# Graph network with two residual norms: the gate of the second stage's bulk loads waits for another semaphore

**Profile.** How to read it: one execution, slowest core, us unless ns; L and a number is a source line. 1 busy time by engine, 2 the same in 40 slices (tenths; PEclk the granted TensorE clock), 3 DMA queues, 4 the chain that set the end, 5 groups by cost and what they waited for, 6 DMA issues and landing times. The chain is left out here.

```text
span 3092.6 us, 50612 instructions
## 1 busy us (share of the span) xinstructions
PE 1542.6 (50%) x14858; PEld 1228.2 (40%) x14858; DVE 1966.4 (64%) x5367; ACT 936.7 (30%) x2650; POOL 2346.9 (76%) x1623
## 2 busy tenths in 40 slices
PE   1243333333233333333248787887777877788200
PEld 1133333333222222232236565655555665566100
DVE  2254444444778878887737676676766676667766
ACT  0000000000233323332224444444444444444432
POOL 0478888888888878888867778777777777777644
PEclk8555555555555655555568888898988889889655
DMA  9869988754999999999966666666777777777699
GB/s 382 294 150 197 196 189 189 178 80 63 228 265 269 265 275 268 266 267 283 270 183 169 185 186 187 187 188 181 194 200 203 208 196 194 204 205 193 207 341 341
DMA packets 537993, 674.63 MB, mean 218 GB/s; under 512 B 193630, under 2 KB 409838, under 8 KB 525450
## 3 DMA queue, kind: packets, MB, share of 16 engines
q1 hardware_dynamic: 337468, 520.07, 51.1%
q0 software_dynamic: 187680, 102.54, 25.6%
q10 hardware_dynamic: 12802, 51.56, 4.1%
HBM read 355.24 MB, written 318.75 MB: 218 GB/s over the span
## 5 line engine op out<-in xcount | busy, mean ns | idle before, releaser
L519 POOL DMA_INDIRECT acc<-pay,targets x391 | 632.1, 1617 | 169.8 <-issue 149.0
L555 POOL DMA_INDIRECT edge_rows<-table,gidx x391 | 389.0, 995 | 126.6 <-issue 117.1
L519 POOL DMA_INDIRECT table<-pay,targets x263 | 409.6, 1558 | 85.9 <-issue 79.2
L519 POOL DMA_INDIRECT table<-held,targetd x263 | 409.1, 1555 | 81.0 <-issue 71.8
L817 PE MATMUL pair<-parts,sames 128*128 128x64 bf16 x5856 | 273.8, 216 | 323.6 <-issue 252.0
L817 PEld LDWEIGHTS pair<-parts,sames 128*128 128x128 bf16 x5856 | 253.7, 114 | 358.3 <-issue 344.2
L808 PE MATMUL pair<-ident,cols 128*128 128x128 f32 x391 | 106.1, 425 | 572.0 <-ACT cols L608 572.0
L871 PE MATMUL pair<-xaT,w 128*128 128x512 f32 x588 | 352.4, 685 | 0.7 <-ACT xaT L669 0.7
L881 PE MATMUL pair<-w2c,hT 128*128 128x64 f32 x2350 | 334.3, 292 | 1.8 <-ACT hT L677 1.7
L881 PEld LDWEIGHTS pair<-w2c,hT 128*128 128x128 f32 x2350 | 328.3, 216 | 4.1 <-ACT hT L677 2.6
L808 PEld LDWEIGHTS pair<-ident,cols 128*128 128x128 f32 x391 | 68.2, 213 | 585.9 <-ACT cols L608 454.2
(11 more groups left out here) (112 smaller groups left out, 3511.3 us busy)
## 6 DMA issues: line engine op xcount, KB each, us to landing
node_rows<-table SPq DMA_DIRECT2D x97, 1280.0 KB, 6.3
table<-node_rows SPq DMA_DIRECT2D x97, 768.0 KB
table<-held SPq DMA_DIRECT2D x24, 2112.0 KB, 9.8
same_kept<-sames SPq DMA_DIRECT2D x97, 320.0 KB, 4.9
sames<-same_kept SPq DMA_DIRECT2D x97, 320.0 KB
early_s<-held ACTq DMA_DIRECT2D x1, 25344.0 KB, 68.2
acc<-held SPq DMA_DIRECT2D x22, 1152.0 KB
node_rows<-in_x SPq DMA_DIRECT2D x97, 256.0 KB, 2.8
```

The costliest lines, as they stand in the source:

```text
L519: nc.gpsimd.indirect_dma_start(dest[:, :], bass.IndirectOffsetOnAxis(ap=target[c][off % 4][:, g:g + 1], axis=0), pay[c][off % 4][:, g * F: ...
L555: nc.gpsimd.indirect_dma_start(xg[off % 4][0:n, g * ROW:(g + 1) * ROW], None, table[:, :], bass.IndirectOffsetOnAxis(ap=gidx[off % 4][0:n, ...
```

**Starting point.**

| what | value |
|---|---|
| time, median of 3 runs | 3094.88 us (3094.6 to 3104.51) |
| the profiled execution | 3094.39 us, its span 3092.6 us |
| busy: GpSimd, VectorE, TensorE, ScalarE | 2346.9, 1966.4, 1542.6, 936.7 us |
| bulk load of node rows | 97 of 1280.0 KB, 6.3 us to landing |
| load of `same_kept` and store of `x1` in a step | 320.0 KB and 256.0 KB |
| DMA share from 2200 to 2600 us | 0.73, 201 GB/s |

**Computes.**

```python
# first layer: edge rows are added to both ends, then a two-layer MLP on every node
agg = zeros.at[src].add(edge_attr_64).at[dst].add(edge_attr_64)
h = relu(concat([x, agg], 1) @ W1 + b1)
x = layernorm(x + h @ W2 + b2)
# second layer: a message per edge from the row of its dst, added up at its src
q, k, v = (einsum('nhf,hfg->nhg', x.reshape(n, 4, 16), W) for W in (Wq, Wk, Wv))
alpha = (q[dst] * k[dst]).sum(-1) / 4 * (edge_weight_n2 * edge_weight)[:, None]
out = segment_sum(alpha[:, :, None] * v[dst], src)
x = layernorm(x + out)
```

**Change tried.** The gate of SyncE's step in the second stage waits on the scatters' semaphore instead of GpSimd's count, for the same steps: 16 for each of the G = 4 transfers of a step.

```diff
             def nodes_step(i, off, stores=True, gated=True):
 
                 if gated:
-                    sp.wait_ge(chain[2]["landed"], at(i, off + 2 - LAG)[0])
+                    sp.wait_ge(chain[2]["scatter"], 16 * G * at(i, off + 2 - LAG)[0])
                 k = at(i, off - AHEAD)[0]
                 if exists(k):
```

**Estimate beforehand.** The prediction took GpSimd's indirect transfers to nearly fill the second stage, with about 62 us of idle time to win. If about half goes, 3095 becomes about 3068 us, range 3030 to 3105.

**Outcome.** About level: a run takes 0.31% less time than it did.

The changed kernel takes 3091.51 us (median of 20 runs, 3080.82 to 3098.01) against 3101.06 us (20 runs, 3094.51 to 3109.88) of the kernel before: ratio 0.9969, 95% interval 0.9958 to 0.9979. That is a small gain, about 9.6 us, a third of the 27 us forecast. They are read here for where the time lies within a step.

The account below looks back on a forecast made before the run.

Parts of the forecast that it names:

- the 27 us forecast: Whole kernel: the gain predicted from GpSimd's idle time in the second stage, 3095 to about 3068 us.
- the waits it was expected to remove: GpSimd's idle time in the second stage beyond usual gaps, about 62 us, of which about half was to go.
- some 62 us of idle time beyond the usual gaps: GpSimd, second stage: 169.8 and 126.6 us of gaps, less about 235 us for 782 usual gaps of 0.30 us.
- The load goes out earlier as forecast: SyncE's bulk load, second stage: claimed to start one and a half to four microseconds earlier and to be over sooner.
- The estimate of 2 us for a scatter's landing: Second stage: the scatter's own landing, SyncE's new word to start, estimated to come 2 us after the scatter's issue.
- The forecast "faster": Whole kernel: faster by over 0.3%, chance 0.55; within 0.3% had 0.26 and slower 0.19.
- a range that also held the 3101.06 us of no change: Whole kernel: the predicted range of 3030 to 3105 us around 3068 us.
- a gather behind it lands about 2 us earlier: Second stage: the load ends sooner, so the gather lands about 2 us earlier, more than the 0.9 us GpSimd loses.
- one step in which load and last gather collided: Second stage: load out at 2210.91, last gather at 2211.56; VectorE idles 5.83 us, GpSimd's next step has a 1.23 us gap.
- half of the 62 us of idle time goes: GpSimd, second stage: if about half its idle time beyond usual gaps goes, 3095 becomes about 3068 us.
- The way to the other side that was named: Second stage: load falls amid every step's gathers; half of 98 steps lose another 0.9 us, about 3139 us; slower had 0.19.

Follow-up runs that it names:

- the thin load: The changed kernel, but from the fifth bulk load on only the first of a partition's eight node rows is loaded: 3076.92 us, ratio 0.9914 to the kernel before.

**Why the prediction's direction was right and its size wrong.**

**The main cause of the outcome.** The change gained only 0.31% because it did not remove the waits it was expected to remove. GpSimd bounds the second stage, and in 34 of 88 steps counted from 1640 to 2820 us (35 before) it still waits, mostly 1.2 to 1.3 us instead of 0.3, ahead of its next scatters. The reason is that gathered rows still come late, and ScalarE makes the indices that GpSimd waits for behind the work on those rows. Two runs show it. With the load gated on the landing of the gathers, so that they no longer compete, no step has the gap and the kernel takes 3051.17 us; GpSimd's transfers themselves are 15.6 us shorter there too, beside 26.8 us less idle time than in the changed kernel. With the load left where the change put it, but the indices made first in ScalarE's step, rows come as late as before, no step has the gap either, and the kernel takes 3062.54 us, 29 us under the changed kernel; GpSimd's idle time fell by the same 28.9 us.

**What held.** GpSimd's order sets the end. The forecast found some 62 us of idle time beyond the usual gaps: those two runs had 23 and 25 us less idle time than the kernel before, and about 26 us of the 62 lie at the stage's start and end, outside the 88 steps. The load goes out earlier as forecast, by 3.0 us on average (4.84 to 1.87 us behind the end of the last scatter's row), and it needs about as long as before (median 6.6 us to landing, before 6.3), so it is over sooner too. The estimate of 2 us for a scatter's landing was close to 1.87 us. The forecast "faster" came true, barely beyond its own 0.3%: 0.31%, interval 0.21 to 0.42%. The time lay within a range that also held the 3101.06 us of no change. That the sign came out right was luck, as the gain that was forecast, from earlier rows, did not come.

**The step that failed.** The forecast said that a load that starts earlier ends earlier, so that a gather behind it lands about 2 us earlier. It was read from one step in which load and last gather collided, and its sum applied it to all. Before, VectorE waited for the rows in 53 of 88 steps, which had them 10.00 us after the last scatter on average; in the other 35, which the sum left out, the load went out behind all four gathers and the rows were there after 7.87 us on average, or sooner. After, the load goes out ahead of the later gathers in every step, and rows come after 10.49 us on average, with a wait in all 88. The mean went from (53 x 10.00 + 35 x 7.87) / 88 = 9.15 to 10.49 us, later and not earlier. So the term "half of the 62 us of idle time goes" measured 32.4 - 29.6 = 2.8 us in the counted steps. The sum also has a slip: half of 62 us would give 3064 us and not 3068.

**The way to the other side that was named**, that the load falls into the middle of every step's gathers and half of the steps lose another 0.9 us, was half right: every step now collides, but the number of steps with a gap hardly changed. Before, 28 of the 35 gaps come two groups of scatters after gathers whose rows were there 5.3 us or more after the last gather, against 1 of the 52 steps without a gap. After, 46 steps pass that mark, and 30 have such a gap behind them. What decides is when the indices are made: ahead of the 16 others they were done 0.5 us or more before the end of the last gather's row, in time for a gap of 0.50 us or less. In steps with a gap they were done later, and the next scatter starts 1.08 to 1.13 us after them in all but one step of each kernel.

**Where the measured 0.3% comes from.** In the steps counted it comes in the main from shorter gathers. In the 88 steps of the profiled executions, 7.2 us shorter in all, the rows of the gathers take 351.2 us before and 346.1 after, the gaps over 0.30 us ahead of the first scatters give 2.8 us, and the scatters take 0.9 us more. Two further runs, with the indices made early, where neither gate leaves a gap, agree: the new gate takes 3064.40 us against 3071.22 us of the old one, with 386.3 against 396.0 us for the gathers, 631.4 against 625.2 for the scatters, and 265.3 against 269.9 us of idle time. Why the gathers are shorter is not shown.

**Where the delay shows in the profile.** In the changed kernel a gather's row ends at 2208.44 us and its rows are there at 2214.31. The Trainium skill, page "Perfetto Trace Analysis", section "DMA Instruction — SWDGE (GPSIMD)", states that the profiled end of such a row is the writing of the last descriptor and not the end of the data's move; the trace agrees, with 5.9 us between the two here. An engine's row alone therefore did not show that the gathers had become later: their rows even got shorter, 983 ns on average instead of 995. The start of VectorE's first addition on the rows did, 10.49 us after the last scatter in the mean instead of 9.15.

**What to carry to other kernels.**

Before a transfer is moved earlier, ask which small latency-bound transfers it will overtake: count in how many steps they are clear of it now, not only how a step looks in which they collide. If a bulk load has a step of slack and the gathers have none, gate the load on the gathers' landing (here 3051.17 us instead of 3091.51). And a cheap operation that feeds the bounding engine (here 0.18 us of index conversion) should not stand behind work that waits for the slow transfer.

**What the runs showed of the hardware.**

- Where GpSimd waits for ScalarE's indices, its next indirect transfer starts about 1.1 us after they are made: 1.08 to 1.13 us in 67 of the 69 steps with a gap, before and after the change together, and 0.88 us in the other two. The usual gap between two transfers is 0.30 us, so indices that are done just as GpSimd ends its last gather already cost it a gap (1.23 us in the steps shown).
- A group of gathers lands 1.9 to 3.5 us after the end of its last row when the bulk load goes out behind it, and 4.6 to 6.2 us after it in the changed kernel, beside a 1280 KB load; with an eighth of that load it is 2.52 us on average.
- The time that GpSimd takes for the same indirect transfer varies with what runs beside it. From 1700 to 2600 us, with early indices and the old gate, gathers that overlap VectorE's addition at L1104 took 1.20 us (34 of them), those beside its conversion at L1032 took 0.95 us (76). With the new gate 16 gathers overlap that addition. L1104 reads two SBUF operands. The Trainium skill, page "GPSIMD Engine Reference", section "Specifications", lists GpSimd's SBUF interfaces as shared with VectorE, with contention from instructions that read two SBUF inputs. The overlaps agree with that in part. All 170 gathers over 1.1 us in that window of the eight profiles overlap the additions at L1101 or L1104 or the multiplication at L1150, which all read two SBUF operands. But many that overlap them are not longer: none of 77 beside that multiplication when the load waits for the gathers. With the thin load no gather overlaps the additions, and 26 are still over 1.1 us, all beside the multiplication. No run here moved VectorE's work alone, so the cause of the longer transfers is not shown.
